# Five instead of four adjacency units through packs on VectorE and a transposing DMA

### What is the reference?

```python
def _L0_gnn_ref(input, adj, weight, bias):
    support = input @ weight
    mask = (adj != 0).astype(support.dtype)
    rank = jnp.cumsum(mask, axis=1)
    deg = rank[:, -1:]
    k = jnp.minimum(deg, 100.0)
    pos = rank - (deg - k)
    w = mask * jnp.where(pos > 0, 0.5 ** (k - pos), 0.0)
    return w @ support + bias

def _L1_gnn_ref(X, adj, W, b):
    deg = jnp.clip(jnp.sum(adj, axis=1, keepdims=True) + 1.0, 1.0, None)
    h_neigh = (adj @ X + X) / deg
    out = jax.nn.relu(jnp.concatenate([X, h_neigh], axis=1) @ W + b)
    norm = jnp.linalg.norm(out, axis=1, keepdims=True)
    return out / jnp.maximum(norm, 1e-12)

x = _layernorm(x + _L0_gnn_ref(x, adj, W0, b0))   # x: 2048 x 64, adj: 2048 x 2048 of 0 and 1
x = _layernorm(x + _L1_gnn_ref(x, adj, W1, b1))
```

### What does the change do?

One more unit, the twelfth in order of loading (row group 2, column block 1), is packed and turned by DMA. With it TensorE's transposes and VectorE's copies at m = 24 and 26 go (in TensorE's program m is two ticks ahead). Its packs stand at m = 18 and 19, those of the third DMA-turned unit of before are split over 23 and 24, and those of the last unit move from 24 to 25.

```diff
-TURNED = 4
+TURNED = 5
 PARAMS_AT = 5
-PIECES = {21: ((0, 0), (0, 1), (0, 2), (0, 3)), 22: ((1, 0), (1, 1), (1, 2), (1, 3)), 23: ((2, 0), (2, 1), (2, 2), (2, 3)), 24: ((3, 0), (3, 1), (3, 2), (3, 3))}
+PIECES = {18: ((0, 0), (0, 1)), 19: ((0, 2), (0, 3)), 21: ((1, 0), (1, 1), (1, 2), (1, 3)),
+          22: ((2, 0), (2, 1), (2, 2), (2, 3)), 23: ((3, 0), (3, 1)), 24: ((3, 2), (3, 3)),
+          25: ((4, 0), (4, 1), (4, 2), (4, 3))}
```

### What did one profiled run look like?

How to read it: one execution, slowest core, us unless ns; L and a number is a source line. 1 busy time by engine, 2 the same in 40 slices (tenths; PEclk the granted TensorE clock), 3 DMA queues, 4 the chain that set the end, 5 groups by cost and what they waited for, 6 DMA issues and landing times.

```text
span 108.7 us, 2400 instructions
## 1 busy us (share of the span) xinstructions
PE 94.6 (87%) x886; PEld 72.8 (67%) x886; DVE 62.7 (58%) x188; ACT 57.4 (53%) x125; POOL 18.8 (17%) x44
## 2 busy tenths in 40 slices
PE   5994879999999999999989999999999999995000
PEld 2462558668677787777755767688988999994000
DVE  2136345474832426999898302125488439999891
ACT  0508426568466574666737886733223208478550
POOL 6200000000000505000166000000000000467860
PEclk9999999999999999999999999999999999999755
DMA  2989999899999999999799900000000000000124
GB/s 63 273 275 327 372 386 385 270 382 392 387 387 386 386 387 387 385 387 251 145 214 118 261 19 6 0 0 0 0 6 0 0 0 6 0 0 16 32 54 93
DMA packets 22314, 20.23 MB, mean 186 GB/s; under 512 B 13600, under 2 KB 14624, under 8 KB 22304
## 3 DMA queue, kind: packets, MB, share of 16 engines
q1 hardware_dynamic: 22144, 20.06, 61.7%
q10 hardware_dynamic: 160, 0.03, 0.1%
HBM read 17.47 MB, written 0.52 MB: 165 GB/s over the span
## 4 chain that ended last, share of the span: by engine, by line
PE 45%; DMA 24%; DVE 17%; SPq 7%; issue 3%; ACT 1%; DVEq 0%
DMA stage<-in_adj_dram 24%; PE acc L873 11%; PE cnt L860 7%; PE cnt L862 7%; PE acc L904 7%; PE cnt L904 5%; SPq L239 4%; PE tmp L841 4%; DVE stats L440 3%; PE tmp L892 3%; DVE t L575 3%; SPq L219 2%; DVE nat L490 2%; DVE t L586 1%; SPq L214 1%
## 5 line engine op out<-in xcount | busy, mean ns | idle before, releaser
L323 ACT ACTIVATE wts<-cnt 128x512 int16<-128x512 f32 x64 | 37.8, 597 | 24.8 <-PE cnt L862 24.4
L873 PEld LDWEIGHTS acc<-sup,wts 128*128 128x128 bf16 x256 | 22.9, 98 | 14.2 <-issue 1.0
L873 PE MATMUL acc<-sup,wts 128*128 128x192 bf16 x256 | 31.3, 246 | 0.5 <-DVE t L457 0.5
L538 DVE COPY adjT<-tmp 128x1024 bf16<-128x1024 bf16 x24 | 16.5, 688 | 16.2 <-PE tmp L841 16.1
L862 PE MATMUL cnt<-adjT,suffix 128*128 128x512 bf16 x64 | 24.2, 379 | 0.0
L860 PE MATMUL cnt<-adjT,rest 128*128 128x512 bf16 x60 | 22.8, 379 | 1.0 <-ACT wts L323 0.7
L841 PE MATMUL tmp<-ident,stage 128*128 128x128 bf16 x192 | 14.8, 220 | 1.9 <-DMA stage<-in_adj_dram 1.9
L278 POOL TENSOR_TENSOR adjT<-adjT,ident 128x128 bf16<-128x128 bf16 x16 | 7.3, 484 | 49.1 <-PE cnt L862 49.1
L841 PEld LDWEIGHTS tmp<-ident,stage 128*128 128x128 bf16 x192 | 12.2, 98 | 4.1 <-DMA stage<-in_adj_dram 3.2
L904 PE MATMUL acc<-ysp,adjT 128*128 128x194 bf16 x128 | 12.1, 247 | 0.0
L904 PEld LDWEIGHTS acc<-ysp,adjT 128*128 128x128 bf16 x128 | 10.8, 98 | 0.2
(11 more groups left out here) (101 smaller groups left out, 89.1 us busy)
## 6 DMA issues: line engine op xcount, KB each, us to landing
stage<-in_adj_dram SPq DMA_DIRECT2D x15, 1024.0 KB, 14.0
stage<-in_adj_dram SPq DMA_DIRECT2D x4, 256.0 KB, 4.2
xs<-in_x_dram SPq DMA_DIRECT2D x2, 256.0 KB, 5.8
out_dram<-xs SPq DMA_DIRECT2D x3, 128.0 KB, 2.0
out_dram<-xs SPq DMA_DIRECT2D x2, 64.0 KB, 1.7
wd<-in_L_gnn_W_dram SPq DMA_DIRECT2D x4, 16.0 KB, 7.9
adjT<-nat SPq DMA_TRANSPOSE x4, 5.7
wd<-in_L_gnn_weight_dram ACTq DMA_DIRECT2D x2, 16.0 KB, 3.6
```

The source lines that it names most:

```text
L323: nc.scalar.activation(wts[:, c, n % WRING, :].bitcast(I16), cnt[:, c, :], ACT.Relu).then_inc(w_ready[c], 1)
L538: nc.vector.tensor_copy(adjT[:, q, bp // 2, :, bp % 2 * 2:bp % 2 * 2 + 2, :], bank.bitcast(BF16).rearrange("p (r k n) -> p r k n", r=RT, k ...
L873: last = nc.tensor.matmul(acc[:, c * RT + r, 0:PD], wts[:, c, n % WRING, r * P:(r + 1) * P], sup[:, b, :], start=(b == NB - 1 and r % 2 == ...
```

### How fast was the old version?

| | before |
|---|---|
| time, median of 2 runs | 110.8 us (109.76 to 111.83) |
| the profiled execution's own time, its span | 110.59 us, 108.7 us |
| TensorE busy | 94.6 us (87%) |
| VectorE busy | 62.7 us (58%) |
| ScalarE busy | 57.4 us (53%) |
| VectorE busy from 40 to 50, 50 to 55, 55 to 60 us | 7.96, 4.57, 4.30 us |
| TensorE busy in the same stretches | 10.00, 4.99, 4.28 us |
| chain that ended last: TensorE, DMA, VectorE | 45%, 24%, 17% |

### What happened to the run time?

Run time went up by 1.8%.

The change made the kernel slower: 113.59 us (median of 11 runs, 111.6 to 117.02) against 111.37 us (10 runs, 109.72 to 113.32). The ratio is 1.0175, interval 1.0107 to 1.0242, which is 1.95 us of 111.37.

What follows compares the result with a forecast made beforehand. The prediction took TensorE as nearly full and hanging on a load, VectorE and the transposing DMAs. From 110.8 us it took 0.5 for less TensorE work and added 1.3 for waits: 111.6 us, range 109.7 to 113.9.

Steps and rivals of the forecast that it cites:

- The fifth transposing DMA waits behind the last load and lands near 54.5 to 55.3: DMA queue: issued near 42.5, the added transposing DMA stands behind the last load (landing 53.45), landing near 54.5 to 55.3.
- TensorE wants the tile at about 53.6, so the waits cost 1.3 us: TensorE wants the fifth DMA's tile at about 53.6 and the next at 57; 1.3 us charged for both waits.
- The data of the fifth unit lands near 39.5, about when its packs ask for it: Early packs on VectorE: by the bytes moved, the unit's data lands near 39.5 us, about when the new packs ask.
- TensorE's work shrinks by 0.9 us, of which 0.5 counts: TensorE ahead of 58.60: 0.9 us less work, but layer-0 sums are still read only at 55.35, so 0.5 us credited.
- both terms of the sum: The 0.5 us credited for less TensorE work and the 1.3 us charged for waits on transposing DMAs' tiles.
- The next transposing DMA's tile slips, too, and is waited for: Tile after the fifth DMA's, wanted by TensorE at 57: slips by up to one transposing DMA, to about 58.
- If it slips between the loads, both waits vanish; if it delays the last load, 114 us: Fifth transposing DMA: early between loads without delaying them, 109.6 us; delaying the last load by 3.5 us, about 114.

### Why was the prediction right in direction and range, and where its sum was off?

The forecast was 111.6 us against 110.8, in a range of 109.7 to 113.9, most likely within 2%; measured were 113.59 us and 1.75% slower. So the direction and the range held; whether the loss is within 2% the interval (1.0107 to 1.0242) leaves open. The forecast loss was 0.8 us; the measured one is 1.95 us (1.2 to 2.7), and two later measurements of the change gave 1.0132 and 1.0070 (1.5 and 0.8 us). That 113.59 lies near the upper end of the range is in part the kernel before, which measured 111.37 over 10 executions where the forecast had started from 110.8 over two.

**The main cause.** The change makes TensorE wait for the tile of a transposing DMA that stands behind the last load in the same queue. In its first trace TensorE paused 2.97 us, 1.34 of it at this tile and 1.63 behind VectorE's early packs, where it had paused 0.72 us before; less 0.90 us of transposes that are gone, 1.35 us are lost. The tile landed 2.6 to 2.8 us after the last load had landed in three traces of the change, in two with the packs moved later and in one with no packs at all, though the transposing DMA had been issued 5.5, 7.4 and 2.5 us behind the load's issue. Counted from the load's issue that is 16.4 to 16.6 us, and 17.9 in the one of these traces in which the load took 15.3 us instead of 13.8 to 13.9. Being earlier with the packs bought nothing, and leaving them out did not take the pauses away: with no packs at all TensorE stood 3.05 us for the tile.

How much of the measured time this wait makes is shown less sharply. With the packs placed late in both kernels, on one chip, the kernel in which TensorE waits for that tile took 1.0142 times the time before (1.0074 to 1.021), and the one in which nobody waits for it took 0.9981 (0.9928 to 1.0033). But the second figure rests on five of its twelve executions; the seven others took 112.97 us and more, and in the one of them that was profiled TensorE stood 2.01 us at the layer-0 sums behind the last load instead. With the packs placed early, as in the change, the kernel without the wait took 1.006 (0.9984 to 1.0136) and the change beside it 1.0132 (1.0067 to 1.0197), which overlap; by the traces taking the wait away gave back 0.75 of the 1.28 us that the change had lost from m = 18 to the first total of layer 1. In both kernels without the wait the unit counts as zeros; the matmuls are the same in number and shape, and the kernel without packs, which has these zeros too, was no faster than the change.

By the Trainium skill, "DMA: Bandwidth & Descriptors", section "Queues, rings and completion order", descriptors are consumed in ring order on each of the DMA engines of a queue. The trace agrees: landings that do not move when the issue moves by 5 us.

**Point by point.**

- *The fifth transposing DMA waits behind the last load and lands near 54.5 to 55.3.* The mechanism was right, the size short: with the last load landing at 53.45 in that trace this is 1.05 to 1.85 us behind it; 2.6 to 2.8 were measured, and TensorE went on 0.34 us later in the change.
- *TensorE wants the tile at about 53.6, so the waits cost 1.3 us.* This is the term that was mis-sized. TensorE wanted it earlier than the 14.6 us behind the last load's issue that this means: in the kernel before it came to this count at 53.17, 14.2 us behind, and with the first transpose gone and no packs at 56.34 - 3.05 = 53.29, 13.7 us behind a load issued at 39.6, and stood 3.05 us. In the change the pause at the tile was 1.34 us, as forecast, but that was luck: 1.63 us of pauses (1.38 and 0.25, from the early packs) had already been spent ahead of it, and in two later traces of the change it was 1.29 and 2.69 us. TensorE's pauses came to 2.97 us (4.32 and 4.30 in the later two), where the sum had 1.3.
- *The data of the fifth unit lands near 39.5, about when its packs ask for it.* Wrong: it landed at 42.84, VectorE stood 2.51 us, and TensorE paused 1.38 us for the layer-0 sums behind it. With these packs alone added to the kernel before it took 1.0115 times as long (1.0028 to 1.0202), so the step would have cost time in any case; in the change it mostly took the place of waiting for the tile. With the packs moved late, the wait for the tile became 1.53 and 1.66 us beside a pause of 1.29 for a late copy, 2.8 to 2.95 us in all.
- *TensorE's work shrinks by 0.9 us, of which 0.5 counts.* The two transposes went, and so did the pauses of 0.50 and 0.22 us in the kernel before, so the gain was larger than the 0.5 credited: 2.97 us of new pauses less 0.72 and 0.90 leave 1.35 us, and the traces differ by 1.28 us from m = 18 to the first total of layer 1. The measured loss of 1.95 us (1.2 to 2.7) holds this. So both terms of the sum were too small, and the errors partly cancelled.
- *The next transposing DMA's tile slips, too, and is waited for.* Not seen in the change, where TensorE had been held up already; with nobody waiting for the first tile, a later one was waited for by 0.47 us.
- *If it slips between the loads, both waits vanish; if it delays the last load, 114 us.* Neither happened: the tile never landed earlier than 16.4 us behind the last load's issue, and the last load landed 13.9 us behind its issue in the change, where it had taken 14.4 before. Over all nine traces with the fifth transposing DMA the last load took 13.8 to 15.4 us, in the two without it 14.4 and 15.3.

**Why 39.5 was wrong.** That figure added up all bytes that the DMA engines had moved and took the unit as landed when its own were in the sum. At 42.84 the engines of the profile after had moved about 14.6 MB (its rates of the first 15 slices add up to 5081 GB/s, times 2.7575 us, is 14.0 MB by 41.36, and 1.48 us at 387 GB/s), while all of x and the twelve units to be there end at 0.52 + 12 x 1.05 = 13.1 MB. So bytes of later units had been moved while this one was not complete. The last load showed the same before the change: 18 slices of 2.7175 us with 6217 GB/s in all are 16.9 MB by 48.9, so all 17.3 MB of x and adjacency would have been there at about 50.5, and the chain of waits has it at 53.45. By the Trainium skill, "DMA: Bandwidth & Descriptors", section "Why a DMA increments its semaphore by 16 and not by 1", the DMA engines of one transfer finish independently and only the full count means that all has landed; landings some 3 us behind the sum agree with that.

### What carries over to other kernels?

Before more work is handed to a queue, count when its transfer lands from the landing of the last transfer ahead of it, not from its own issue: issued at 42.1 or 47.6, this one landed at 56.0 and 56.7, both times 2.6 to 2.7 us behind that load. Read landings from rows (issue plus time to landing, here 14 us for a load), not from a sum of bytes: with several transfers under way the sum was 3 us too early, twice. And when two waits stand one behind the other on an engine, taking the first away may only lengthen the second; a run in which nothing waits for the suspected tile shows which wait comes next, here the one for the layer-0 sums behind the last load.

### What did the runs show of the hardware that was not expected?

TensorE's granted clock fell to 0.57 in the stretch of 56 to 60 us of the kernel without packs, right after TensorE had stood 3.05 us; a mean between its levels of 2.4 and 1.2 GHz. Its matmul of the counts behind the pause took 0.59 us instead of 0.38. In two further executions of the change it had stood 2.78 and 2.69 us in one piece, and the clock stayed at 1.00; but with late packs and no wait for the tile it had stood 2.01 us, and the clock was 0.57 in the stretch of 60 to 64 us behind that pause. The length of the pause alone does not sort these four cases; what does is not shown.

The issue of a transposing DMA occupies SyncE's queue while the load ahead is being moved: 8.2 us in the change and 11.1 us in the kernel without packs, in both until 13.6 to 13.7 us after the last load's issue (45.13 + 8.2 = 53.33 and 42.10 + 11.09 = 53.19, less 39.6), and that load landed 13.9 and 13.8 us after it. Loads can come later by 1.9 us from one execution of the same program to the next (the fifth unit at 42.84 and at 44.74), and the kernel with the change followed: from m = 18 to the first total of layer 1 these two executions took 51.63 and 53.00 us.
